# A graph layer and a mixture of experts on one core: TensorE's step reordered, its ring offsets held in registers

**Trace summary.** The page is one execution under the profiler, slowest core; times in us unless marked ns, Lnnn a source line. Parts: engine busy times, 40 slices in busy tenths (PEclk is TensorE's granted clock), DMA queues, the critical chain, the costliest instruction groups (busy, mean ns, idle before and its releaser), DMA issues. The chain is left out here.

```text
span 3448.5 us, 69528 instructions
## 1 busy us (share of the span) xinstructions
PE 1954.3 (57%) x11945; PEld 1259.1 (37%) x11946; DVE 1487.8 (43%) x4639; ACT 982.4 (28%) x2429; POOL 2168.1 (63%) x2005
## 2 busy tenths in 40 slices
PE   0144466666666666766666666565455454335565
PEld 0022244444444444444444444333232221113444
DVE  7745554454545544445544454353333141112311
ACT  5412333333333333323332233132130110001333
POOL 3465535755566576676777777777777777774222
PEclk9977788888888888888888788787676675556799
DMA  7534323433344344343444444444444433332232
GB/s 233 176 108 139 117 70 94 103 94 89 94 104 105 97 109 100 94 116 102 111 112 104 114 120 112 112 117 112 111 115 110 105 109 109 96 107 67 60 55 32
DMA packets 272164, 365.05 MB, mean 106 GB/s; under 512 B 98842, under 2 KB 212250, under 8 KB 271518
## 3 DMA queue, kind: packets, MB, share of 16 engines
q0 software_dynamic: 114672, 260.63, 30.1%
q10 hardware_dynamic: 68830, 64.68, 6.3%
q1 hardware_dynamic: 88016, 33.23, 3.7%
HBM read 272.84 MB, written 85.52 MB: 104 GB/s over the span
## 5 line engine op out<-in xcount | busy, mean ns | idle before, releaser
L631 POOL DMA_INDIRECT ring<-normed_rows,idx_now x1568 | 1569.3, 1001 | 559.9 <-issue 437.8
L775 PE MATMUL psum<-ring,onehot 128*128 x1968 | 640.2, 469 | 625.3 <-PEq L771 607.3
L775 PEld LDWEIGHTS psum<-ring,onehot 128*128 x1968 | 216.9, 111 | 1001.8 <-issue 886.3
L647 POOL DMA_INDIRECT out<-ys,node x207 | 340.6, 1645 | 322.3 <-POOLq L646 254.5
L901 PE MATMUL psum<-xhi,w1hi 128*128 128x128 f16 x1656 | 411.3, 254 | 224.7 <-PEq L896 222.5
L1109 ACT ACTIVATE g<-psum,fb1s 128x128 f32<-128x128 f32 x828 | 237.3, 367 | 1032.9 <-ACTq L1107 1021.5
L1293 DVE TENSOR_TENSOR onehot<-iota_k,dst_f 128x512 f32 x492 | 342.1, 696 | 299.1 <-DVEq L1290 289.3
L901 PE MATMUL psum<-xlo,w1hi 128*128 128x128 f16 x1656 | 406.2, 251 | 0.0
L901 PE MATMUL psum<-xhi,w1lo 128*128 128x128 f16 x1656 | 402.2, 248 | 0.8
L637 POOL DMA_INDIRECT routed_rows<-rows,pos x200 | 204.8, 1024 | 308.7 <-POOLq L653 253.3
L1532 DVE TENSOR_TENSOR hid_lo<-g,hid_hi 128x512 f16<-128x512 f32 x207 | 143.4, 693 | 355.2 <-DVEq L1531 352.7
(11 more groups left out here) (201 smaller groups left out, 2767.6 us busy)
## 6 DMA issues: line engine op xcount, KB each, us to landing
tile_in<-routed_rows ACTq DMA_DIRECT2D x207, 136.0 KB, 2.3
ring<-normed_rows,idx_now POOLq DMA_INDIRECT x1568
xin<-in_x SPq DMA_DIRECT2D x10, 1280.0 KB, 8.8
normed_rows<-pair SPq DMA_DIRECT2D x10, 1280.0 KB
xw<-in_x ACTq DMA_DIRECT2D x25, 512.0 KB, 4.1
out<-y ACTq DMA_DIRECT2D x25, 512.0 KB
ys<-in_ffn_W ACTq DMA_DIRECT2D x16, 512.0 KB, 3.9
idx_now<-in_src_cols SPq DMA_DIRECT2D x398, 2.0 KB
```

The lines of the kernel that those rows point to most:

```text
L631: pool.indirect_dma_start(ring[:, (g * U + j) * 2 * D:(g * U + j + 1) * 2 * D], None, table, bass.IndirectOffsetOnAxis(ap=idx_now[:, g, j: ...
L647: pool.indirect_dma_start(out, bass.IndirectOffsetOnAxis(ap=node[:, q:q + 1], axis=0), ys[:, q, :], None, compute_op=ALU.add).then_inc(add ...
L775: ins = pe.matmul(agg(bank), onehot[:, bass.ds(at + j * P, P)], ring[:, bass.ds(row + j * 2 * D, 2 * D)], start=start and j == 0, stop=False)
```

**Old kernel.**

| | us | share of the span |
|---|---|---|
| time, median of 3 | 3449.76 | |
| profiled execution, its own time | 3450.22 | |
| its span | 3448.5 | |
| TensorE matmuls busy | 1954.3 | 57% |
| VectorE busy | 1487.8 | 43% |
| ScalarE busy | 982.4 | 28% |
| GpSimd busy | 2168.1 | 63% |
| GpSimd, gathers of edge rows (1568) | 1569.3 | |
| idle before those gathers | 559.9 | |
| TensorE, edge sums (1968 matmuls) | 640.2 | |
| idle before those | 625.3 | |

**Task.**

```python
def gnn(h, src, dst):                          # 12500 nodes x 256, 200000 edges
    agg = segment_sum(h[src], dst)             # dst sorted, dense towards low nodes
    z = (1 + eps) * h + agg
    z = relu(z @ W1 + b1) @ W2 + b2
    return relu(layernorm(z + h) * gamma + beta)

def ffn(x):                                    # 8 experts, the top 2 of each row
    xn = layernorm(x) * gamma + beta
    w_full = softmax over the top 2 of (xn @ Wr + br), 0 elsewhere
    return sum over e of w_full[:, e] * (gelu(xn @ W1[e] + b1[e]) @ W2[e] + b2[e])

x = x + gnn(layernorm(x), src, dst)
x = x + ffn(layernorm(x))
```

**Change tried.** TensorE and VectorE keep the offset into a ring in elements (step added, then masked), where they kept a batch number and multiplied. In the first expert layer one register holds the address for three matmuls, in the second likewise; the expert's number is loaded once a tile into one of two registers, where it was loaded again for the second layer (on ScalarE too). In TensorE's step the sums of window 2 and their wait go ahead of `route`, which goes from slot 0 to slot 1, behind the turn of tile 0, followed by `turn_z`; `gnn1` goes from slot 4 to the head of slot 3; `turn_x` goes from slots 28 and 29 to slot 31, behind the sums of slot 30. Tile 0 is turned in slot 1 and not 2, and ScalarE and VectorE follow the new order.

```diff
@@ slots
         def turn_slot(m):
-            return 2 if m == 0 else 3 * m + 1
+            return 1 if m == 0 else 3 * m + 1
@@ TensorE
-            pe.reg_mov(held, G - 1)
+            expert = [pe.alloc_register(f"expert{n}") for n in range(2)]
+            RSTEP, OSTEP = U * 2 * D, U * P
+            pe.reg_mov(held, (G - 1) * RSTEP)
             def sum_batch(bank, start):
...
-                at = pe.snap(pe.snap(spare, min_val=0, max_val=G - 1) * (U * P))
-                row = pe.snap(pe.snap(held, min_val=0, max_val=G - 1) * (U * 2 * D))
+                at = pe.snap(spare, min_val=0, max_val=(G - 1) * OSTEP)
+                row = pe.snap(held, min_val=0, max_val=(G - 1) * RSTEP)
...
-                pe.reg_add(spare, spare, 1)
-                pe.reg_alu(spare, spare, G - 1, ALU.bitwise_and)
+                pe.reg_add(spare, spare, OSTEP)
+                pe.reg_alu(spare, spare, G * OSTEP - 1, ALU.bitwise_and)
             def sum_new(bank, n):
...
-                    pe.reg_add(held, held, 1)
-                    pe.reg_alu(held, held, G - 1, ALU.bitwise_and)
+                    pe.reg_add(held, held, RSTEP)
+                    pe.reg_alu(held, held, G * RSTEP - 1, ALU.bitwise_and)
             def expert_in(m):
-                pe.reg_load(expert, tab[0:1, 1, m:m + 1])
-                at = pe.snap(pe.snap(expert, min_val=0, max_val=E - 1) * (KD * H))
+                pe.reg_load(expert[m % 2], tab[0:1, 1, m:m + 1])
+                at = pe.snap(pe.snap(expert[m % 2], min_val=0, max_val=E - 1) * (KD * H))
...
+                        here = pe.snap(at + (k * H + c * P))
                         for w, v in ((w1hi, xhi), (w1lo, xhi), (w1hi, xlo)):
-                            ins = pe.matmul(f1(m)[:, c * P:(c + 1) * P], w[:, bass.ds(at + (k * H + c * P), P)],
+                            ins = pe.matmul(f1(m)[:, c * P:(c + 1) * P], w[:, bass.ds(here, P)],
             def expert_out(m):
-                pe.reg_load(expert, tab[0:1, 1, m:m + 1])
-                e = pe.snap(expert, min_val=0, max_val=E - 1)
+                e = pe.snap(expert[m % 2], min_val=0, max_val=E - 1)
...
+                    here = pe.snap(at + k * D)
-                        ins = pe.matmul(f2, v[m % 2][:, k * P:(k + 1) * P], w[:, bass.ds(at + k * D, D)],
+                        ins = pe.matmul(f2, v[m % 2][:, k * P:(k + 1) * P], w[:, bass.ds(here, D)],
@@ TensorE, body of a step
                     if n == 0:
+                        pe.wait_ge(z_ready, 1)
+                        pe.sem_inc(z_ready, -1)
+                        sum_edges(4 * b + 2, 0)
                         if not prepares(b):
                             pe.wait_ge(tab_pe, 1)
                             pe.sem_inc(tab_pe, -1)
-                        route()
+                    if n == 3:
+                        gnn1(0, mB, mB_free)
                     if not prepares(b):
                         tiles(n)
                     if n == 1:
-                        pe.wait_ge(z_ready, 1)
-                        pe.sem_inc(z_ready, -1)
-                        sum_edges(4 * b + 2, 0)
+                        route()
+                        turn_z(0, mB, mB_free)
                     if n == 2:
-                        turn_z(0, mB, mB_free)
                         rank_rows()
                     if n == 4:
-                        gnn1(0, mB, mB_free)
                         sum_edges(4 * b + 3, 1)
...
-                    if n == 28:
+                    if n == 31:
                         turn_x(0, mA, mA_free)
-                    if n == 29:
                         turn_x(1, mB, mB_free)
@@ ScalarE
             def scale_out(m):
-                act.reg_load(expert, tab[0:1, 1, m:m + 1])
...
             def tiles(n):
+                if n == 0:
+                    act.wait_ge(tab_act, 1)
+                    act.sem_inc(tab_act, -1)
+                    load_tile(0)
+                    load_tile(1)
...
-                if n == 1:
-                    act.wait_ge(tab_act, 1)
-                    act.sem_inc(tab_act, -1)
-                    load_tile(0)
-                    load_tile(1)
...
-                    if n == 28:
+                    if n == 31:
                         copy_xT(0, mA, mA_free)
-                    if n == 29:
                         copy_xT(1, mB, mB_free)
@@ VectorE, body of a step
-                    if n == 0:
-                        top_two()
-                    if n == 1:
-                        choose()
-                        gates()
-                    if n == 2:
-                        places()
                     if prepares(b):
                         prepare(b, n)
                     else:
                         tiles(n)
+                    if n == 1:
+                        top_two()
+                        choose()
+                    if n == 2:
+                        gates()
+                        places()
                     if n == 2:
                         onehots(4 * b + 3, 1)
```

More of the change, by code:

```diff
@@ L764, in _ @@
             held, spare = pe.alloc_register("held"), pe.alloc_register("spare")
-            left, now, expert = (pe.alloc_register(n) for n in ("left", "now", "expert"))
-            pe.reg_mov(held, G - 1)
+            left, now = pe.alloc_register("left"), pe.alloc_register("now")
+            expert = [pe.alloc_register(f"expert{n}") for n in range(2)]
+            RSTEP, OSTEP = U * 2 * D, U * P
+            pe.reg_mov(held, (G - 1) * RSTEP)
             pe.reg_mov(spare, 0)
@@ L1003, in tail @@
                         pe.sem_inc(tab_pe, -1)
+                    tiles(n)
+                    if n == 1:
                         route()
-                    tiles(n)
                     if n == 2:
@@ L1022, in _ @@
         def _(act):
-            at_row, expert = act.alloc_register("at_row"), act.alloc_register("expert")
+            at_row = act.alloc_register("at_row")
+            expert = [act.alloc_register(f"expert{n}") for n in range(2)]
             w_pieces = [(fW1[e].rearrange("(k p) h -> p k h", p=P), KD) for e in range(E)] + \
@@ L1103, in gelu @@
             def gelu(m):
-                act.reg_load(expert, tab[0:1, 1, m:m + 1])
-                at = act.snap(act.snap(expert, min_val=0, max_val=E - 1) * KH)
+                act.reg_load(expert[m % 2], tab[0:1, 1, m:m + 1])
+                at = act.snap(act.snap(expert[m % 2], min_val=0, max_val=E - 1) * KH)
                 act.wait_ge(f1_ready, 1)
@@ L1116, in scale_out @@
             def scale_out(m):
-                act.reg_load(expert, tab[0:1, 1, m:m + 1])
-                gate = act.snap(act.snap(expert, min_val=0, max_val=E - 1) + (m % NT * RW + AT_GATE))
+                gate = act.snap(act.snap(expert[m % 2], min_val=0, max_val=E - 1) + (m % NT * RW + AT_GATE))
                 act.wait_ge(f2_ready, 1)
@@ L1223, in body @@
                         norm_x(b, 1 - s, 1)
-                    if n == 1:
-                        gate_tanh()
                     if not prepares(b):
                         tiles(n)
-                    if n == 2:
+                    if n == 1:
                         copy_zT(mB, mB_free)
-                    if n == 4:
+                        gate_tanh()
+                    if n == 3:
                         relu_a(0, mB, mB_free)
@@ L1290, in onehot_batch @@
                 dve.sem_inc(onehot_free, -1)
-                to = dve.snap(dve.snap(spare, min_val=0, max_val=G - 1) * (U * P))
+                to = dve.snap(spare, min_val=0, max_val=(G - 1) * U * P)
                 at = dve.snap(tile, min_val=0, max_val=TCOLS - U)
@@ L1296, in onehot_batch @@
                                   ALU.is_equal).then_inc(onehot_ready, 1)
-                dve.reg_add(spare, spare, 1)
-                dve.reg_alu(spare, spare, G - 1, ALU.bitwise_and)
+                dve.reg_add(spare, spare, U * P)
+                dve.reg_alu(spare, spare, G * U * P - 1, ALU.bitwise_and)
             def open_window(k, half):
```

**Estimate beforehand.** TensorE's work and own waits were taken to bound 300 to 2300 us, GpSimd the dense stage. Terms 20 + 10 + 20 + 10 - 25 = 35 us in 1200, some 58 in 2000, gave 3390 us, range 3320 to 3460.

**Effect.** About level: a run takes 0.36% more time than it did.

The changed kernel took 3461.11 us (median of 12 runs, 3454.61 to 3463.58), the kernel before 3447.44 us (12 runs, 3441.98 to 3456.67): a ratio of 1.0036, 95% interval 1.0027 to 1.0045. It is slower by 0.36%, about 12 us by this ratio, and not faster.

The account below looks back on a forecast made before the run.

Parts of the forecast that it names:

- The regimes: GpSimd busy 228 of 300 us in the dense stage; from 300 to 2300 us TensorE's own waits, where the change pays.
- The registers and tile 0's early low half: TensorE's waits in 1200 us: masked offsets save 20 us, bias register load 10, first layer's address and early half 20.
- The late turn of the rows: Rows' turn on TensorE: most of its 8 us wait moves to the sums; gain 1 us a step, 10 us.
- Routing behind the sums: Routing no longer fills TensorE's wait for one-hots, ranks wait for its top-two: loss 2 to 3 us a step, 25 us.
- The strongest way to be slower: Routing and ranking lengthen 22 steps by over 4 us, GpSimd holds gathers, address savings were hidden: 3500 us; chance 0.14.

**Why the prediction was wrong.**

Forecast were 3390 us and a gain of 58 us; measured was a loss of 12 us. The main cause of the measured outcome: routing was put behind the sums of window 2. Its 1.92 us, and the 2.77 us that the ranks then wait for the top-two, came onto the path to the ranks; with routing, and the top-two and choice behind it on VectorE, put back ahead of those sums and nothing else undone, the kernel went from 0.36% slower than before to 0.92% faster. The forecast had this loss at about the right size. What it had wrong is the gain that was to outweigh it, above all that of the registers.

- **The regimes.** The prediction said that the change acts where few edges come (300 to 2300 us) and hardly in the dense stage. That was right: from 2700 to 3000 us GpSimd was busy 226 of 300 us, after 228, and the last four steps took 932 us, after 933.
- **The registers and tile 0's early low half: 50 us in 1200, or 83 us in the 2000 us of the stretch. This is the step that failed.** The prediction counted 20 us for masked ring offsets, 10 us for a register load less ahead of the second layer's bias, and 20 us for one address for three matmuls and the early low half. With the register edits alone, in the old order, the kernel gained 17 us in all (ratio 0.9951). The address for three matmuls did not exist as a saving: the first layer has the same instructions in both programs, and the traces differ by 906 instructions, all accounted for by one register operation a batch and one register load a tile on two engines. The other two parts did shorten the waits where they stand, by 12 and 16 us in 1200 us, but the wait ahead of the first layer grew by 13 us. That wait is mostly not the queue's own work: in the kernel before, 86 of its 104.5 us lie in gaps that end 0.3 us behind VectorE's low half of the tile, and with the register edits 99 of 117.2 us do. So TensorE came earlier to an operand that was not there yet. I had taken idle time ahead of an instruction for the queue's own work, where most of this one was a wait for another engine. In the changed kernel the first layer's wait fell from 104.5 to 86.9 us, but the ranks just ahead of it wait 22.7 us more, and the graph layer's product now stands between the two; what the early low half is worth by itself was not run and stays open.
- **The late turn of the rows: a gain of 1 us a step.** The mechanism was right: the wait moved to the sums, whose one-hots come behind the same rows (turn 88.6 to 0.9 us, sums 99.0 to 228.1 us of wait). The size was near: with the turn put back early a middle step was 1.4 us longer and the kernel took 23 us more, where the prediction's share for 2000 us was 17.
- **Routing behind the sums: a loss of 2 to 3 us a step, 25 us in 1200.** This was right: with routing put back, a middle step (the mean of steps 6 to 17) was 2.2 us shorter, the kernel 44 us, where 25 in 1200 make 42 in 2000.
- **The strongest way to be slower**, with 0.14 for any slowdown over 0.3%, named much of what happened: routing and ranks later, and GpSimd holding its gathers for the places of the routed rows, which come from the ranks. Its size (over 4 us a step, 3500 us) was too large; the ranks came 0.8 us later and a middle step was 0.4 us longer. The saved register steps were hidden in part only, as they gained 17 us by themselves. In seven of the twelve middle steps of the changed kernel the sums of window 3 end 14.6 to 15.6 us behind the places, because GpSimd stands at its wait for the places (13.47 us in one step) and fetches the last batch afterwards. Where that wait was moved two batches on, both kernels became faster, the changed one from 1.0036 to 0.9867 and the one before to 0.9895 of the time before. The hold is therefore a cost of both kernels, and by it the lateness of the ranks reaches the sums. Without it the changed kernel is no longer seen to be slower, but in the middle steps it is level (98.94 against 98.85 us) and not ahead, although it has the saved register steps; so the hold is not the whole of the loss.

So the sum with the measured terms is 17 + 23 - 44 us, a loss of 4 us, where 12 us were measured. The three parts were measured on two kernels, each with an interval of 5 to 8 us to either side; the 8 us left over are within what these add up to, and no cause for them is claimed. The parts that were not run by themselves (the early low half, the graph layer's product ahead of the first expert layer, ScalarE's order, the tail) are in them too.

**What to carry to other kernels.**

Idle time ahead of an instruction is not the price of the queue's work: before counting a saved register step, see whether the instruction that it saves is in the compiled list at all, and whether the operand would have been there any earlier. A product that fits into a wait, as routing did while TensorE waited for one-hots, should not be moved behind that wait, above all if another engine must answer it before the queue can go on. And a wait in a queue that also fetches for others, as GpSimd's for the places, belongs where its answer is already there: here two batches later were worth over 1%.

**What the runs showed of the hardware.**

Behind a wait TensorE ran at half its clock in this kernel. Its granted clock in the 2.8 us ahead of the ranks, and in the 3.8 us behind them, in the changed kernel (start:end, us, busy time of PE, PEld, DVE, ACT and POOL, then the clock):

```profile
1305.10:1307.90 2.80, 0.07 (x1) 0.00 (x0) 1.96 (x19) 0.80 (x2) 0.00 (x0) 0.64 0.00 0
1308.20:1312.00 3.80, 3.80 (x14) 2.89 (x12) 1.70 (x11) 0.00 (x0) 0.91 (x1) 0.50 0.03 6
```

and in the kernel before, in the stretch of the same eight matmuls of the graph layer, which there run right behind the first expert layer:

```profile
1308.90:1310.80 1.90, 1.90 (x11) 1.57 (x10) 1.85 (x3) 1.67 (x5) 1.60 (x2) 1.00 0.20 73
```

At 0.50, which is the level of 1.2 GHz, the eight matmuls took 3.75 us; at 1.00, or 2.4 GHz, 1.89 us. With routing put back ahead of the sums they took 1.97 us in such a step. This step of the kernel before is one of its quickest: over steps 6 to 17 the eight took 3.70 us on average in the changed kernel, 2.80 us in the kernel before and 1.96 us with routing put back. In the kernel before the low clock falls more on the 24 matmuls of tile 0's first expert layer, which stand behind a wait of 2.65 us there and ran at 0.50 from 1306.05 to 1308.60 us. The two groups together took 5.6 us in the changed kernel, 5.4 us before and 3.5 us with routing put back. So they cost about the same before and after the change; where they took less, TensorE stood longer ahead of the last batch of window 3 (5.0 us a step against 4.3 us in the changed kernel), and part of the saving was waited out there. The Trainium skill says on "TensorE: Matmul & The Clock Gate", Part 1, "What's actually happening", that the clock is throttled by default and that activity releases it; the trace agrees, with 0.50 behind a stretch in which TensorE was busy 0.07 of 2.80 us.

A register load from SBUF stands 0.30 us in TensorE's queue (median of 207, 0.302 us), and with the register edits alone, which take one of two such loads out of every tile, the wait ahead of the bias fell from 23.7 us (93 tiles) to 7.4 us (95 tiles).
